# Sixteen TensorE transposes of the identity before tile 0's, with head, dense part and transposes regrouped, in a recommendation tower

## The chip, the cores and the metric

One NeuronCore of one Trainium2 chip runs the whole program. The metric is the device time of one execution in microseconds. The engines are TensorE (PE; PEld is its weight load), VectorE (DVE), ScalarE (ACT), GpSimd (POOL) and SyncE (SP); a name with a q is an engine's queue, which also issues DMAs.

## What is computed

For 512 samples, 39 embedding rows of 16 numbers are gathered from 39 tables. Two layers of a compressed interaction network follow, of which the sums over the 16 dimensions go, with 16 dense inputs, through three dense layers. Cut from the reference:

```python
e = jnp.stack([tbl_0[ids[:, 0]], ..., tbl_38[ids[:, 38]]], axis=1)
for W in (W0, W1):
    h = jnp.einsum('bfd,bqd,hfq->bhd', x0, h, Wr)   # x0 = e, first h = e
    outs.append(h)
z = jnp.sum(jnp.concatenate(outs, axis=1), axis=2)
h = jnp.concatenate([z, dense_ctx], axis=1)
h = jnp.maximum(h @ W_top1 + b_top1, 0.0)
h = jnp.maximum(h @ W_top2 + b_top2, 0.0)
y = h @ W_top3
```

## The kernel before, in words

The batch is four tiles t of 128 samples; a tile is four chunks c of 32 samples, 512 columns of (sample, dimension). Step s = 4t + c. Each engine runs a program written out by hand; semaphores order them.

*Head.* Of the 39 fields, 18 are gathered by POOL with indirect DMAs for every tile (L367). The 21 small ones come for tiles 0 and 1 from an image of their tables in SBUF: PE spreads the ids (`spread`, L700), DVE marks one-hot rows (`mark_rows`, L562), PE looks up (`look_up`, L717, seven a tile, two records to a matmul), DVE selects (`select`, L578 and L583). All of tile 0, then all of tile 1; then DVE writes constants (L655 to L665) and both DVE and ACT repeat x along its fields (L594, L595, L385).

*Tile.* PE transposes x in four rounds of four (`turn_x`, L739). A record of a transpose is one instruction; other f32 matmuls have two. For tile 0 the rounds go to four banks and ACT and DVE copy the first chunk first (`keep_first_quarter`), ACT the rest (`keep_other_quarters`); `pick_fan` (L748) makes two shifted stacks of 39 rows by matmul. For tiles 1 to 3 all rounds go through the bank T; rounds 0 to 2 stand between the groups of the tile's last step, and ACT copies each (L412).

*Step.* Shifted copies of x (`stacks`: three plain ones of 117 rows, two fans of three pieces) are made by nine DMAs on SP's queue (L331 fans, L338 plains), in the order of steps. DVE multiplies them to seven `pairs` tiles n = 0 to 6 (L627); n = 0 to 3 use fan 0, n = 4 to 6 fan 1. PE's layer 1 (L775; L762 in step 0) runs four groups g of seven matmuls. Step 0 uses four banks, SIDE. ACT copies the result (`keep_rows`, L441), PE forms the gram products (`form_gram`, L813, 32-row tiles) with x_diag, which comes from `turn_xcols` (L793) and ACT (L425); ACT and DVE copy the gram banks (L452, L638).

*Between tiles.* After step 4t + 3: `form_gram`, `turn_xcols` of the next tile, and the second layer of this tile (39 matmuls, L829) in two pieces. Then, between the groups of step 4t + 4: `top1` (per quarter m a dense matmul of 16 rows, L842, one with z1, L844, one with z2, L846), `top2` (L866), `top3` (L874), each with ACT's ReLU between. For the last tile these stand alone (L851, L853, L857).

## Time and profile before

| | us |
|---|---|
| median of 3 runs (lowest, highest) | 254.17 (252.94, 256.57) |
| the profiled execution | 254.37 |
| its span, first to last instruction | 252.6 |
| busy: PE, DVE, ACT, POOL | 226.8, 116.1, 51.7, 116.3 |

The span leaves out what lies before the first and after the last instruction. PE's busy time counts pipelined matmuls, so that a high share tells where PE is occupied, not that it runs at its best. A chain of waits follows the execution back from its last instruction.

### The profile page before, as it was taken

To read this page: it belongs to the slowest core of one execution; us is meant where nothing else is said; L and a number is where in the kernel's file an instruction comes from. 1 tells how busy PE (TensorE), PEld (TensorE's weight loads), DVE (VectorE), ACT (ScalarE), POOL (GpSimd) and SP (SyncE) were. 2 spreads that over 40 slices of the span, in tenths; PEclk is the share of its full clock that TensorE was granted. 3 is DMA by queue.
4 is the path that set the end of the run, shared out by engine and by line. 5 is a ranking of instruction groups with operands and counts; after the bars stand their busy time and mean duration, and the time that the engine had idled before them with its cause. 6 is when DMAs were issued, how large, how long until landed. Compare 5 with 4: busy or idle time off the path is not lost.

```text
span 252.6 us, 5182 instructions
## 1 busy us (share of the span) xinstructions
PE 226.8 (90%) x2154; PEld 211.3 (84%) x2154; DVE 116.1 (46%) x213; ACT 51.7 (20%) x122; POOL 116.3 (46%) x122
## 2 busy tenths in 40 slices
PE   3868658999978999999799999997999999997994
PEld 2857656999978988999798989997989899996973
DVE  6698943858511355386104653761035636611000
ACT  0001121043035201221434012113340121222003
POOL 5777777878777787877777781000000000000000
PEclk9996877799979999999999999999999999999999
DMA  6796005665001555540005555400043455000000
GB/s 227 234 376 163 8 8 156 186 185 175 17 10 18 173 167 158 161 128 9 7 9 152 164 166 169 135 3 0 3 136 126 159 160 170 19 3 0 0 3 0
DMA packets 16753, 26.14 MB, mean 103 GB/s; under 512 B 4212, under 2 KB 6697, under 8 KB 16602
## 3 DMA queue, kind: packets, MB, share of 16 engines
q1 hardware_dynamic: 12766, 23.29, 27.9%
q0 software_dynamic: 3648, 0.94, 3.9%
q10 hardware_dynamic: 316, 1.58, 1.7%
q8 instruction: 17, 0.28, 0.5%
q14 instruction: 6, 0.05, 0.1%
HBM read 7.10 MB, written 0.00 MB: 28 GB/s over the span
## 4 chain that ended last, share of the span: by engine, by line
PE 78%; DVE 6%; DMA 5%; issue 3%; ACT 3%; SPq 2%; ACTq 0%; DVEq 0%
PE layer_bank L775 38%; PE tower_bank L829 11%; PE gram_bank L813 7%; PE gram_bank L717 4%; DMA stacks<-x_turned 3%; PE turn_bank L739 2%; DVE chosen L578 2%; DMA image_sb<-image 2%; PE tower_bank L866 2%; PE tower_bank L844 2%; PE tower_bank L842 2%; PE gram_bank L762 2%; SPq L331 1%; PE tower_bank L846 1%; DVE lookup_space L562 1%
## 5 line engine op out<-in xcount | busy, mean ns | idle before, releaser
L367 POOL DMA_INDIRECT x<-tbl,idx x114 | 115.5, 1013 | 35.8 <-issue 34.4
L775 PE MATMUL layer_bank<-w_t,pairs 117*128 117x128 f32 x840 | 102.6, 279 | 0.1
L775 PEld LDWEIGHTS layer_bank<-w_t,pairs 117*128 117x128 f32 x840 | 98.0, 194 | 2.0 <-issue 0.7
L627 DVE TENSOR_TENSOR pairs<-stacks 117x512 f32<-117x512 f32 x90 | 58.2, 687 | 20.5 <-DMA stacks<-x_turned 19.3
L638 DVE COPY lookup_space<-gram_bank 128x320 f32<-128x320 f32 x32 | 14.2, 486 | 60.2 <-PE gram_bank L813 60.2
L829 PE MATMUL tower_bank<-lookup_space,w_t 128*128 128x128 f32 x312 | 36.6, 274 | 2.6 <-DVE lookup_space L638 2.6
L829 PEld LDWEIGHTS tower_bank<-lookup_space,w_t 128*128 128x128 f32 x312 | 35.4, 189 | 3.1 <-issue 2.9
L627 DVE TENSOR_TENSOR pairs<-x_turned,stacks 117x512 f32<-117x512 f32 x15 | 10.3, 689 | 23.0 <-PE layer_bank L775 9.8
L813 PE MATMUL gram_bank<-x_diag,h_rows 32*128 32x80 f32 x512 | 18.1, 278 | 1.4 <-ACT h_rows L441 1.4
L813 PEld LDWEIGHTS gram_bank<-x_diag,h_rows 32*128 32x128 f32 x512 | 15.7, 186 | 3.6 <-ACT h_rows L441 2.2
L452 ACT ACTIVATE lookup_space<-gram_bank 128x320 f32<-128x320 f32 x32 | 12.2, 434 | 28.6 <-PE gram_bank L813 28.6
L441 ACT ACTIVATE h_rows<-layer_bank 128x512 f32<-128x512 f32 x15 | 9.0, 597 | 40.5 <-PE layer_bank L775 40.5
L717 PE MATMUL gram_bank<-image_sb,lookup_space 128*128 128x160 f32 (+1 forms) x84 | 16.4, 380 | 0.7 <-DMA image_sb<-image 0.7
L739 PE MATMUL turn_bank<-ident,x 128*126 128x128 f32 x52 | 8.9, 297 | 8.7 <-ACT x L385 4.5
L717 PEld LDWEIGHTS gram_bank<-image_sb,lookup_space 128*128 128x128 f32 x84 | 16.0, 277 | 0.9 <-DVE lookup_space L562 0.8
L739 PEld LDWEIGHTS turn_bank<-ident,x 128*126 128x126 f32 x52 | 7.1, 191 | 9.4 <-ACT x L385 4.9
L700 PE MATMUL layer_bank<-low,ident 21*128 21x128 bf16 x42 | 5.4, 269 | 7.3 <-DVE lookup_space L562 4.2
L700 PEld LDWEIGHTS layer_bank<-low,ident 21*128 21x128 bf16 x42 | 3.2, 114 | 9.3 <-DVE lookup_space L562 6.2
L425 ACT ACTIVATE x_diag<-turn_bank,own 128x312 f32<-128x312 f32 x16 | 7.9, 556 | 10.5 <-PE turn_bank L793 10.5
L578 DVE TENSOR_TENSOR chosen<-gram_bank,mask 128x480 f32<-128x480 f32 (+3 forms) x14 | 8.5, 605 | 3.1 <-PE gram_bank L717 3.0
L412 ACT ACTIVATE x_turned<-turn_bank 126x512 f32<-126x512 f32 x12 | 7.2, 596 | 12.5 <-PE turn_bank L739 12.5
L583 DVE TENSOR_REDUCE x<-chosen 128x48 f32<-128x480 f32 (+3 forms) x14 | 8.5, 606 | 0.5
(92 smaller groups left out, 135.4 us busy)
## 6 DMA issues: line engine op xcount, KB each, us to landing
stacks<-x_turned SPq DMA_DIRECT2D x48, 234.0 KB
stacks<-x_turned SPq DMA_DIRECT2D x90, 78.0 KB
w_t<-w SPq DMA_DIRECT2D x1, 2496.0 KB, 11.3
x<-tbl,idx POOLq DMA_INDIRECT x114, 2.7
image_sb<-image ACTq DMA_DIRECT2D x1, 880.0 KB, 5.8
image_sb<-image ACTq DMA_DIRECT2D x1, 640.0 KB, 4.1
wt_z<-wt SPq DMA_DIRECT2D x1, 512.0 KB
wt_sb<-wt SPq DMA_DIRECT2D x1, 512.0 KB
```

The source lines that it names most:

```text
L367: nc.gpsimd.indirect_dma_start(out=x2[:, t % 2, f * DIM:(f + 1) * DIM], out_offset=None, in_=tables[f], in_offset=bass.IndirectOffsetOnAxi ...
L441: nc.scalar.activation(h1_rows[:, s % 2, :, :], L[s % 2][:].rearrange("p (g q) -> p g q", q=HID), ACT.Copy).then_inc(rows_kept, 1)
L452: nc.scalar.activation(gram_blocks[:, c, i, :, :], G[i][:, 0:BANK_COLS].rearrange("p (g n) -> p g n", n=SLAB), ACT.Copy).then_inc(gram_kep ...
L578: nc.vector.tensor_tensor(to, lookup_bank(t, l)[:, 0:n * DIM * k].rearrange("p (f d k) -> p f d k", d=DIM, k=k), mask[:, t, f0:f1, 0:k].un ...
L627: nc.vector.tensor_tensor(pairs[0:rows, pair_slot(s, n), :], plain_stack(plain, s, slice(0, rows)), other, ALU.mult).then_inc(pair_formed, 1)
L638: nc.vector.tensor_copy(gram_blocks[:, c, i, :, :], G[i][:, 0:BANK_COLS].rearrange("p (g n) -> p g n", n=SLAB)).then_inc(gram_kept_dve, 1)
L700: last = nc.tensor.matmul(spread_bank(t, i)[:, (f - f0) * P:(f - f0 + 1) * P], ident16[:, f:f + 1].broadcast_to([SMALL, P]), low16[:, t * ...
L717: last = nc.tensor.matmul(lookup_bank(t, l)[:, (f - f0) * each:(f - f0 + 1) * each], onehot[:, f, t * P:(t + 1) * P], image_sb[:, image_at ...
L739: last = nc.tensor.transpose(to[0:TURNED, j * P:(j + 1) * P], rows, ident[:])
L775: last = nc.tensor.matmul(L[s % 2][:, g * P:(g + 1) * P], pairs[0:rows, pair_slot(s, n), g * P:(g + 1) * P], w0_t[0:rows, n, :], start=(n ...
L813: last = nc.tensor.matmul(G[i][:, g * SHARE * XF:(g + 1) * SHARE * XF], h1_rows[rows, s % 2, g, :], x_diag[rows, t % 2, c * GROUPS + g, :, ...
L829: last = nc.tensor.matmul(z2_bank, w1_t[:, f, :], gram[:, :, f, :], start=(f == 0), stop=(f == FIELDS - 1))
```

## The change

*Head.* The constants are written ahead of tile 0's selects. Of tile 1's seven lookups two (LOOK_EARLY) stay in the head; the others go into step 0 on PE, their selects between or behind pairs on DVE (LOOK_LATE). The dense part of top1 is computed once for all 512 samples (`dense_layer`, four matmuls of 512 columns, between tile 1's spreads), its bias added by ACT into `dense_part`; its loads go to the front of SP's queue. Sixteen transposes of the identity (WARM) into a bank that nobody reads stand ahead of tile 0's transposes. Step 0's first plain stack is made by a matmul (`pick_plain`) and an ACT copy; ACT's queue issues the plains of steps 1 to 3.

*Transposes.* For tiles 1 to 3 the four rounds stand together behind the last group of the step, in four banks; ACT copies rounds 0 and 2, DVE 1 and 3. The second half of `turn_xcols` has its own bank. The second layer is one piece.

*Tops.* `top1` has the z1 and z2 matmuls alone; DVE adds `dense_part` in two halves (`sum_top1`, in the chunk of pairs of step 4t + 5, ahead of n = 5), ACT applies the ReLU to halves. `top2` moves to g = 3, `top3` to the next step. For the last tile the z1 part runs ahead of the second layer, and `top2` starts with the first half.

```diff
-TURN_AT = (1, 2, 3)
 TOP1_AT = 1
-TOP2_AT = 2
-Y_AT = 3
-Z2_SPLIT = 10
+TOP2_AT = 3
 DVE_GRAM_AT = 3
+DVE_TOP1_AT = 5
+LOOK_EARLY = 2
+WARM = 16
+LOOK_LATE = {(0, 1): (2,), (0, 2): (3,), (1, 6): (4, 5, 6)}
+PLAIN_ACT = (1, 2, 3)
...
+        PLAIN_BANK = L[1]
         SIDE = (L[0], T, G[0], G[1])
+        ROUNDS = (T, L[0], Z, L[1])
+        DENSE_BANKS = (T, Z)
...
+            late = {2: G[2], 3: G[2], 4: G[3], 5: Z, 6: G[2]}
+            return late[l] if t and l >= LOOK_EARLY else G[(NL * t + l) % 4]
...
+            sp.dma_start(dense_t[:], dense).then_inc(dense_in, 16)
+            sp.dma_start(wt1_d[:], wt1[2 * HID:2 * HID + DENSE, :]).then_inc(dense_in, 16)
+            sp.dma_start(b1_sb[:], b1).then_inc(dense_in, 16)
...
+                if s not in PLAIN_ACT:
+                    for plain in range(1 if s else 2, len(PLAIN)):
+                        sp.dma_start(plain_stack(plain, s, slice(0, ROWS)),
+                                     turned_cols(t, c, slice(PLAIN[plain], PLAIN[plain] + ROWS))
+                                     ).then_inc(stack_in[s % 2][plain - 1], 16)
...
+            def keep_plain():
+                act.wait_ge(plain_done, 1)
+                nc.scalar.activation(plain_stack(1, 0, slice(0, ROWS)), PLAIN_BANK[0:ROWS, :], ACT.Copy
+                                     ).then_inc(plain_kept, 1)
+            def make_plains(s):
+                if s == 1:
+                    act.wait_ge(x_kept, CHUNKS)
+                else:
+                    act.wait_ge(pair_formed, NT * (s - 1))
+                for plain in range(1, len(PLAIN)):
+                    act.dma_start(plain_stack(plain, s, slice(0, ROWS)),
+                                  turned_cols(0, s, slice(PLAIN[plain], PLAIN[plain] + ROWS))
+                                  ).then_inc(stack_in[s % 2][plain - 1], 16)
+            def keep_dense(m):
+                if m == 0:
+                    act.wait_ge(dense_in, 16 * DENSE_LOADS)
+                act.wait_ge(dense_done, m + 1)
+                nc.scalar.activation(dense_part[:, m, :], DENSE_BANKS[m % 2][:], ACT.Identity,
+                                     bias=b1_sb[:, m:m + 1]).then_inc(dense_kept, 1)
...
+            keep_other_quarters(0)
+            keep_plain()
+            for r in range(1, CHUNKS):
                 keep_other_quarters(r)
+            make_plains(1)
+            make_plains(2)
...
+                    if s == 1 and g == 1:
+                        make_plains(3)
                 if c == CHUNKS - 1:
+                    if t + 1 < BTILES:
+                        repeat_fields(t + 1)
                     keep_rows(s)
                     if t + 1 < BTILES:
-                        keep_turned(t + 1, CHUNKS - 1)
+                        for r in ROUNDS_ACT:
+                            keep_turned(t + 1, r)
                     keep_gram(s)
...
+            def keep_turned(t, r):
+                dve.wait_ge(x_turned_done, CHUNKS * t + r + 1)
+                to = x_turned[0:TURNED, t % 2, :].rearrange("p (b d) -> p b d", d=DIM)
+                nc.vector.tensor_copy(to[:, :, 4 * r:4 * r + 4],
+                                      ROUNDS[r][0:TURNED, :].rearrange("p (d b) -> p b d", b=P)
+                                      ).then_inc(x_kept_dve, 1)
+            def sum_top1(t):
+                if t == 0:
+                    dve.wait_ge(dense_kept, M1)
+                dve.wait_ge(top1_done, t + 1)
+                if t:
+                    dve.wait_ge(top1_kept, 2 * t)
+                for half in range(2):
+                    m = slice(2 * half, 2 * half + 2)
+                    other = dense_part[:, m, t * P:(t + 1) * P]
+                    if t == BTILES - 1:
+                        dve.wait_ge(pre_kept, 1)
+                        other = pre_sum[:, m, :]
+                    nc.vector.tensor_tensor(hid1_sum[:, m, :],
+                                            top1_bank(t)[:].rearrange("p (m b) -> p m b", b=P)[:, m, :], other,
+                                            ALU.add).then_inc(top1_summed, 1)
+            def sum_pre():
+                dve.wait_ge(pre_done, 1)
+                nc.vector.tensor_tensor(pre_sum, pre_bank[:].rearrange("p (m b) -> p m b", b=P),
+                                        dense_part[:, :, (BTILES - 1) * P:BTILES * P], ALU.add).then_inc(pre_kept, 1)
...
+            def form_chunk(s):
+                t, c = divmod(s - 1, CHUNKS)
+                for n in range(NT):
+                    if s >= 3 and c < CHUNKS - 1 and c and n == DVE_GRAM_AT:
+                        keep_gram(s - 2)
+                    if t and c == 0 and n == DVE_TOP1_AT:
+                        sum_top1(t - 1)
+                    if s < STEPS:
+                        form_pairs(s, n)
+                    for l in LOOK_LATE.get((s, n), ()):
+                        select(1, l)
+            form_chunk(0)
...
+                if t and l == 2:
+                    pe.wait_ge(x_kept, CHUNKS)
+                elif t and l in (3, 6):
+                    pe.wait_ge(selected, NL + (3 if l == 3 else 4))
+                elif t and l == 4:
+                    pe.wait_ge(pair_formed, 4)
+                elif t and l == 5:
+                    pe.wait_ge(pair_formed, NT)
+                elif at >= 4:
...
+            def dense_layer(m):
+                if m == 0:
+                    pe.wait_ge(dense_in, 16 * DENSE_LOADS)
+                if m >= 2:
+                    pe.wait_ge(dense_kept, m - 1)
+                last = nc.tensor.matmul(DENSE_BANKS[m % 2][:], wt1_d[:, m * P:(m + 1) * P], dense_t[:],
+                                        start=True, stop=True)
+                last.then_inc(dense_done, 1)
...
+            def top1_z1(bank, last):
+                for m in range(M1):
+                    done = nc.tensor.matmul(bank[:, m * P:(m + 1) * P], wt1_z[:, 0, m * P:(m + 1) * P],
+                                            gram[:, :, FIELDS, :], start=True, stop=True)
+                done.then_inc(last, 1)
             def top1(t):
                 if t == 0:
                     pe.wait_ge(small_in, 16 * SMALL_LOADS)
+                pe.wait_ge(z2_kept, t + 1)
+                bank = top1_bank(t)
+                for m in range(M1):
+                    cols = slice(m * P, (m + 1) * P)
+                    if t < BTILES - 1:
+                        nc.tensor.matmul(bank[:, cols], wt1_z[:, 0, cols], gram[:, :, FIELDS, :],
+                                         start=True, stop=False)
+                    last = nc.tensor.matmul(bank[:, cols], wt1_z[:, 1, cols], z2_sb[:],
+                                            start=(t == BTILES - 1), stop=True)
+                last.then_inc(top1_done, 1)
...
+                if i < M1:
+                    dense_layer(i)
+            for l in range(LOOK_EARLY):
                 look_up(1, l)
+            pe.wait_ge(onehot_done, NS * LOOK_TILES)
+            pe.wait_ge(ident_done, 1)
+            for _ in range(WARM):
+                nc.tensor.transpose(L[1][:, 0:P], ident[:], ident[:])
             for r in range(CHUNKS):
                 turn_x(0, r)
...
+                        for r in range(CHUNKS):
+                            turn_x(t + 1, r)
                     form_gram(s)
                     if t + 1 < BTILES:
                         turn_xcols(t + 1, 0)
-                        second_layer(t, 0, Z2_SPLIT)
                         turn_xcols(t + 1, 1)
-                        second_layer(t, Z2_SPLIT, FIELDS)
+                        second_layer(t)
             last_tile = BTILES - 1
...
+            pe.wait_ge(gram_kept_act, TILES_R // 2 * STEPS)
+            pe.wait_ge(gram_kept_dve, TILES_R // 2 * STEPS)
+            top1_z1(pre_bank, pre_done)
+            second_layer(last_tile)
```

PE, from the last gram product but one to the second layer, at a change of tile (turn_bank is T, x in SBUF, gram_bank the four gram banks). Before:

```order
L813 MATMUL gram_bank<-x_diag,h_rows 128x80 x16
L739 MATMUL turn_bank<-ident,x 126x128 x4
L775 MATMUL layer_bank<-w_t,pairs 128x128 x7
L739 MATMUL turn_bank<-ident,x 126x128 x4
L775 MATMUL layer_bank<-w_t,pairs 128x128 x7
L739 MATMUL turn_bank<-ident,x 126x128 x4
L775 MATMUL layer_bank<-w_t,pairs 128x128 x7
L739 MATMUL turn_bank<-ident,x 126x128 x4
L813 MATMUL gram_bank<-x_diag,h_rows 128x80 x16
L793 MATMUL turn_bank<-ident,x_turned 128x39 x8
L829 MATMUL tower_bank<-lookup_space,w_t 128x128 x10
L793 MATMUL turn_bank<-ident,x_turned 128x39 x8
```

And now:

```order
L1002 MATMUL gram_bank<-x_diag,h_rows 128x80 x16
L958 MATMUL layer_bank<-w_t,pairs 128x128 x21
L898 MATMUL turn_bank<-ident,x 126x128 x4
L898 MATMUL layer_bank<-ident,x 126x128 x4
L898 MATMUL tower_bank<-ident,x 126x128 x4
L898 MATMUL layer_bank<-ident,x 126x128 x4
L1002 MATMUL gram_bank<-x_diag,h_rows 128x80 x16
L979 MATMUL turn_bank<-ident,x_turned 128x39 x8
L979 MATMUL layer_bank<-ident,x_turned 128x39 x8
L1020 MATMUL tower_bank<-lookup_space,w_t 128x128 x39
```

The rounds of transposes moved behind layer 1's groups, and turn_xcols no longer parts the second layer.

PE from tile 1's spreads to tile 0's transposes (low and ident are the ids and a one-row selector, image_sb the tables). Before:

```order
L717 MATMUL gram_bank<-image_sb,lookup_space 128x160 x11
L700 MATMUL layer_bank<-low,ident 128x128 x21
L717 MATMUL gram_bank<-image_sb,lookup_space 128x128 x10
L717 MATMUL gram_bank<-image_sb,lookup_space 128x160 x11
L739 MATMUL turn_bank<-ident,x 126x128 x4
L739 MATMUL gram_bank<-ident,x 126x128 x12
L748 MATMUL gram_bank<-x_turned,fan_pick 117x512
L748 MATMUL tower_bank<-x_turned,fan_pick 117x512
```

And now:

```order
L926 MATMUL turn_bank<-dense_t,wt_d 128x512
L837 MATMUL layer_bank<-low,ident 128x128 x4
L926 MATMUL tower_bank<-dense_t,wt_d 128x512
L837 MATMUL layer_bank<-low,ident 128x128 x5
L866 MATMUL gram_bank<-image_sb,lookup_space 128x128 x8
L1086 MATMUL layer_bank<-ident 128x128 x16
L898 MATMUL turn_bank<-ident,x 126x128 x4
L898 MATMUL gram_bank<-ident,x 126x128 x12
L907 MATMUL gram_bank<-x_turned,fan_pick 117x512
L915 MATMUL layer_bank<-x_turned,plain_pick 117x512
```

Dense matmuls came between the spreads, five of the lookups left, and the identity's transposes came in.

DVE, in the chunks of pairs of steps 4 and 5 (hid_sum, new, takes the sum with dense_part). Before:

```order
L638 COPY lookup_space<-gram_bank 128x4x80 x4
L627 TENSOR_TENSOR pairs<-x_turned,stacks 117x512
L627 TENSOR_TENSOR pairs<-stacks 117x512 x5
L627 TENSOR_TENSOR pairs<-stacks 78x512
L627 TENSOR_TENSOR pairs<-x_turned,stacks 117x512
L627 TENSOR_TENSOR pairs<-stacks 117x512 x5
L627 TENSOR_TENSOR pairs<-stacks 78x512
```

And now:

```order
L711 TENSOR_TENSOR pairs<-x_turned,stacks 117x512
L711 TENSOR_TENSOR pairs<-stacks 117x512 x5
L711 TENSOR_TENSOR pairs<-stacks 78x512
L711 TENSOR_TENSOR pairs<-x_turned,stacks 117x512
L711 TENSOR_TENSOR pairs<-stacks 117x512 x4
L749 TENSOR_TENSOR hid_sum<-tower_bank,dense_part 128x256 x2
L711 TENSOR_TENSOR pairs<-stacks 117x512
L711 TENSOR_TENSOR pairs<-stacks 78x512
L711 TENSOR_TENSOR pairs<-x_turned,stacks 117x512
L711 TENSOR_TENSOR pairs<-stacks 117x512 x2
L722 COPY lookup_space<-gram_bank 128x4x80 x2
```

Two sums stand between the fifth and the sixth pair of step 5, behind pairs that wait for that step's stacks.

## Rows read from the trace of the kernel before

**Rows 1.** the page's second part: granted clock of TensorE in 40 slices, in tenths.

```profile
PEclk9996877799979999999999999999999999999999
```

**Rows 2.** chain of waits, head: start us, us, engine, tile and line.

```profile
26.62 0.43 DVE chosen L578
...
33.33 0.39 DVE x L594
33.92 1.11 PE turn_bank L739 x4
35.03 2.53 PE gram_bank L739 x12
...
50.25 1.66 PE layer_bank L775 x14
```

**Rows 3.** timeline, head: start us, us, engine, line; idle before and what ended it.

```profile
9.79 0.69 DVE L578 TENSOR_TENSOR chosen<-gram_bank,mask 128x512 f32<-128x512 f32 x1 [2.05 <-PE gram_bank L717]
...
13.99 2.27 SPq L315 DMA_DIRECT2D b_sb<-b  x1
...
19.29 0.39 PE L700 MATMUL layer_bank<-low,ident 21*128 21x128 bf16 x4 [2.80 <-DVE lookup_space L562]
...
26.78 0.72 ACT L385 ACTIVATE x<-x 128x624 f32<-128x624 f32 x1 [6.84 <-DMA x<-tbl,idx]
...
38.02 1.08 PE L748 MATMUL gram_bank<-x_turned,fan_pick 39*117 39x512 f32 x2 [0.48 <-DVE x_turned L602]
```

**Rows 4.** windows: length, busy PE, PEld, DVE, ACT, POOL; clock, DMA share, GB/s.

```profile
33.50:34.00 0.50, 0.08 (x1) 0.09 (x1) 0.36 (x2) 0.00 (x0) 0.50 (x1) 0.96 0.17 15
34.00:34.50 0.50, 0.50 (x3) 0.50 (x4) 0.00 (x0) 0.00 (x0) 0.50 (x1) 0.50 0.00 0
...
37.00:37.50 0.50, 0.50 (x3) 0.19 (x1) 0.07 (x1) 0.00 (x0) 0.20 (x2) 0.63 0.00 0
...
40.50:41.00 0.50, 0.50 (x6) 0.50 (x4) 0.00 (x0) 0.00 (x0) 0.41 (x1) 0.79 0.68 160
```

**Rows 5.** chain of waits, changes of tile, tile 0 first, then tile 1.

```profile
72.02 2.99 PE layer_bank L775 x14
...
123.02 0.31 issue
...
124.42 0.71 PE turn_bank L739 x4
...
126.69 0.44 PE turn_bank L739 x4
127.13 1.56 PE layer_bank L775 x14
...
130.73 0.61 ACT h_rows L441
...
132.65 0.34 issue
...
133.62 2.47 PE tower_bank L829 x20
...
144.95 0.41 PE tower_bank L842 x2
...
146.00 0.41 PE tower_bank L842 x2
```

**Rows 6.** timeline, tile 1 to tile 2: SyncE's queue and DVE.

```profile
131.84 2.33 SPq L331 DMA_DIRECT2D stacks<-x_turned  x3
...
142.40 1.89 DVE L627 TENSOR_TENSOR pairs<-stacks 117x512 f32<-117x512 f32 x3 [0.17 <-DMA stacks<-x_turned]
...
148.27 1.89 DVE L627 TENSOR_TENSOR pairs<-stacks 117x512 f32<-117x512 f32 x3 [0.56 <-DMA stacks<-x_turned]
```

**Rows 7.** chain of waits, tail.

```profile
241.87 0.41 PE turn_bank L851 x2
...
245.41 0.45 PE layer_bank L857 x4
```

More of the change, by code:

```diff
@@ L259, in turned_cols, with cols_bank @@
             return x_turned[rows, t % 2, c * COLS:(c + 1) * COLS]
+        def cols_bank(t, half):
+            return L[0] if t and half else T
         def plain_stack(plain, s, rows):
@@ L273, in fan_loads, with plain_loads @@
             return BLOCKS * (s // 2 + (s % 2))
+        def plain_loads(plain, s):
+            return s // 2 + 1 - (1 if plain == 1 and s % 2 == 0 else 0)
         def pair_at(s, n):
@@ L669, in _ @@
             keep_first_quarter(3)
-            for n in range(NT):
-                form_pairs(0, n)
+            def form_chunk(s):
[8 more added lines that the diff above has]
+                    for l in LOOK_LATE.get((s, n), ()):
+                        select(1, l)
+            form_chunk(0)
             for s in range(STEPS):
@@ L888, in _ @@
             pick_fan(0)
+            pick_plain()
             pick_fan(1)
```

236 lines of the change are left out of this document (127 added, 109 removed).

## Prediction

> **What bounds the kernel now.** I read the page first, then the chain of waits, then the timeline of the head and of one change of tile. The page's slices are to show where TensorE (PE) had which clock [rows 1]. The span is 252.6 us; the profiled execution took 254.37, 1.77 more, and the median of the runs shown is 254.17. Page averages hide two regimes, and the chain shows them [rows 2]. Until about 34 us the chain runs over VectorE (DVE): the one-hot lookups of both first tiles are finished before tile 0 is transposed at 33.92, and step 1 begins at 50.25. From there on PE sets the pace, and what is not work on PE is short holes at the changes of tile.
>
> The head in detail [rows 3]: DVE waits 2.05 us for the first lookup, then it is the engine that everything waits for. The gathered rows of tile 0 are there at 26.78, so nothing but DVE keeps tile 0 from starting then. TensorE's granted clock is read from the windows [rows 4]: it is at 1.00 (2.4 GHz) while PE stands idle before 33.9, falls to 0.50 (1.2 GHz) with the first transposes, is back between 37.0 and 37.5, and falls again at about 40.8, just after matmuls of 39 rows.
>
> At the change from tile 1 to tile 2 the chain [rows 5] has three holes: 123.02 to 124.42 (ScalarE (ACT) copies a gram bank, then the repeat of x, then PE may transpose), 0.61 at 130.73 (h_rows), 132.65 to 133.62 (gram copies before the second layer). Together 3.0 us. Tile 0 has these and a stretch at the lower clock: 14 matmul records take 2.99 instead of 1.56.
>
> **The change, part by part.** All sums start from the profiled execution, 254.4.
>
> *Head, up to tile 0's transposes.* Five of tile 1's seven selects leave the path: with the small copies behind them (x_diag's ones, ident_twice, fan_pick) they fill the chain from 26.62 to 33.33, 6.7 us [rows 2]. The copies, about 1 us of this, move into DVE's 2.05 us wait [rows 3], with one more for plain_pick; hidden there, some 1.3 us if that wait were gone. So 33.92 - 6.7 = 27.2, and the gather allows it: ACT's repeat, 26.78 + 0.72, ends at 27.50. Against it stand the four dense matmuls put between tile 1's spreads. Each has 512 columns as the fan picks have, about 1.0 us [rows 3]. PE stands 2.80 us idle before the second group of spreads, which takes two of them; the other two stand between groups that DVE consumes every 0.65 us, and each delays them by 0.4. That gives 28.0 with the clock up. The clock is the doubt: these matmuls have 16 rows, and 39-row matmuls did not keep it up [rows 4]. If it is down, the last two dense matmuls take 2 us each, and the sixteen lookup records left 3.4 instead of 1.8: 29.2 to 30.2. The sixteen warm transposes cost 0.11 each, 1.8 us, at 2.4 GHz (four take 0.44, rows 5), 0.21 each, 3.4 us, at 1.2 GHz (twelve take 2.53, rows 2); they start about 23.5 and end before the repeat of x does, so they are covered by DVE; without that cover they cost their length. The three small loads go ahead of the image's wait on SyncE's queue; they share the DMA engines with the image, and I give them nothing to 0.3 us. I take 28.3, a gain of 5.6.
>
> *From there to step 1.* Before, 50.25 - 33.92 = 16.3 us. After, with the clock up: transposes 1.8 instead of 3.64; quarter copies 0.5; picks 1.0 each, and the plain stack now comes from the second pick and an ACT copy instead of a DMA. But that ACT copy goes ahead of quarters 1 to 3, and the first step waits for three quarters: it begins 5.9 us after the transposes. Then it runs hand in hand with DVE, whose queue now holds select, pair, select, pair: tile of four matmuls 0.9 (14 records take 1.56, rows 5), lookup 0.45, select 0.86 (two of 0.43, rows 2), pair 0.65, second select 1.3 (480 columns, an estimate from the 0.86 of 256), four pairs 2.6, last tile 0.9 with what lies between, 8.2 us; then three lookups of 160 columns on PE, 16 records of 0.14, 2.2. 5.9 + 8.2 + 2.2 = 16.3, no gain. With the clock down in the first step some 2.6 more. Half of it: 17.6. Step 1 begins at 28.3 + 17.6 = 45.9, 4.3 us earlier. Ends: 44.3 (all up) and 50.0 (transposes from 30.2, clock down to the end of the picks).
>
> *Steps 1 to 3.* The three late selects on DVE (3.6 us) lie beside PE's steps. ACT now issues DMAs between its two x_diag copies; at 0.78 us each (three take 2.33, rows 6) form_gram(0) waits some 0.4 more. Loss 0.4.
>
> *Change of tile.* All four transposes now follow the last group into four banks, and DVE takes two of the copies. The first hole goes, since the repeat of x runs beside three groups of layer 1. The second is covered by the transposes (3 x 0.44 against an h_rows copy of 0.61). The third is covered by turn_xcols (2 x 0.62). What is late next is the stacks of the next tile. Before, SyncE starts them at 131.84, 1.1 after layer 1's end; after, it waits for DVE's second copy: four transposes 1.77, 0.2 to DVE, 0.7 copy, that is 2.7 after layer 1's end E. DVE's last three pairs start 10.6 after the first issue and take 1.89 [rows 6]: E + 15.2. PE starts the step at E + 13.1 (1.8 transposes, 1.1 grams, 1.2 turn_xcols, 39 matmuls of 0.23) and wants the last pair six matmuls on, at E + 14.4: 0.8 lost. And a new wait: the dense sum stands on DVE behind pair 4 of the following step. That pair starts 16.4 after the first issue [rows 6]; with the pair, the sum's halves (about 0.45 each for 256 columns, estimated between a third of 1.89 for 512 columns and ACT's copies) and the ReLU it is E + 21.2 when PE may start the second top layer. PE is there at E + 20.4 (13.1 + 0.8, three groups of 1.56, top1's 1.8). Behind PE's wait stand the third group's layer 1 and the third top layer, so another 0.8 goes. Net per change: 3.0 - 1.6 = 1.4.
>
> *Dense part.* Per tile, eight 16-row records leave, and each turn of rows costs its neighbour too: from 144.95 to 146.00 one quarter takes 1.05 [rows 5], without the dense pair it is two pairs of 0.22, 0.45. 4 x 0.6 = 2.4 us for tiles 0 to 2, as far as the stacks leave it: the last paragraph counted PE's arrival with it removed. Sum for tiles 1 and 2: 1.4 + 2.4 = 3.8, less an estimated 0.4 for copies that now stand further from layer 1's end: 3.4 each. Tile 0 has 1.4 more at the lower clock, which goes with the hole that let it fall: 4.8. Together 11.6.
>
> *Tail.* Before, four dense and four first-half pairs follow the second layer (241.87 to 245.41) [rows 7]; the first halves now run ahead of it (0.9), the dense is gone, the second halves wait 0.6 for z2. 0.9 + 0.6 against 3.54: 2.0 gained; then DVE sums, two ReLUs and a split second layer take what four ReLUs and the second top layer took, within an estimated 0.3.
>
> Sum: 254.4 - 4.3 + 0.4 - 11.6 - 2.0 = 236.9, **237**.
>
> **A rule weighed.** Row: from 33.92 on PE does nothing but sixteen transposes, after 4 us of idleness, and the clock is up between 37.0 and 37.5 [rows 4]. The Trainium skill, "TensorE: Matmul & The Clock Gate", Part 4: PE-mode transpose, says that the full clock "doesn't engage" for transposes, since they don't count as busy in the same way. By that rule the warm transposes would hold nothing and the time would be that of the second rival; by the row they work. The measurement decides for the row, here with a chance left for the rule.
>
> **Rivals.**
> (a) *The stacks don't limit.* If the DMA queue, freed of the plains of steps 1 to 3 and of DVE's waits, delivers as PE goes, the 1.6 us lost at each change and the 0.4 are saved, 6.0, and the first step at full clock gives 1.3: 230. For it: DVE's pairs wait for single DMAs, not all. Against: at two changes PE stands exactly at those pairs.
> (b) *The warm transposes hold nothing.* They run at 0.21 each, tile 0 starts at 30.2, its transposes and the first step run at 1.2 GHz, step 1 starts at 50.0: head gain 0.2, total 241. For it: the fall at 40.8 behind busy PE. Against: the rise at 37.
> (c) *ACT's queue.* Its nine DMA issues take not 0.78 but the 2.27 us that one issue on SyncE took while the queue was full [rows 3]: 9 x 1.5 = 13.4 us before the first h_rows copies: 250.5, no difference that can be told. Against: at 40.5 the DMA share is 0.68 [rows 4], so no queue is full.
> (d) *Slower.* PE is left at 1.2 GHz. Each change of tile now puts sixteen transposes of x, the 32-row grams and the sixteen of turn_xcols in one stretch of 4 us, none of it layer 1. If the clock falls there and does not return, a step's 56 records of layer 1 take 12.5 instead of 6.2 us (four times 1.56). Slower than before by 2% it decides from 17.4 + 5 = 22.4 us lost, that is 45 us of work at the lower clock, about one tile of four: 260. For it: the falls at 33.9 and 40.8. Against: 0.9 or more in every slice from the thirteenth on [rows 1].
>
> **How the numbers follow.** Forecast 0.52, (a) 0.25, (b) 0.16, (c) 0.05, (d) 0.02. A measurement of this kernel tells about 2% from no change. The forecast, (a) and (b) are all faster by more: 0.93; (c) is within: 0.05; (d) slower: 0.02. The range reaches from (a) to a little beyond (b): 228 to 244.
>
> **What would show it.** Right: the first transpose of x at 27.5 to 29; clock 1.00 there; step 1 at 44 to 48; no hole ahead of the transposes at changes of tile, instead PE idle of about 0.8 in the first layer 1 group (waiting for DVE pairs) and ahead of the second top layer (waiting for ACT's ReLU); a top1 quarter of 0.45; y about 2 us sooner after the second layer. Wrong: transposes after 31, step 1 at 50 or later, a wait of ACT on its own DMAs, or DVE pairs later than 16 us after layer 1's end.

## The result, and the profile after

The changed kernel takes 245.76 us, the median of 4 runs (242.85 to 247.01); the kernel before took 254.26 beside it (252.94 to 256.57). The ratio is 0.958, with a 95% interval of 0.944 to 0.971: faster, as forecast, but 8.8 us above the forecast of 237.0 and 1.8 above the upper end of the range. Medians are over all runs, while ratios leave out runs that stood over 1.5% above the fastest of their kernel. The four runs spread with the mean granted clock that each of them got: 242.85 us at 0.965, 244.64 at 0.958, and 246.88 and 247.01 at 0.944. The profiled execution is the one of 246.88, with a span of 245.1; the steps below are measured in it, so they show the clock's losses nearly at their largest.

TensorE's (PE's) granted clock on the page of the kernel after, to be held against [rows 1]:

```profile
PEclk9995685999999998899999999999999979999799
```

A slice is 6.1 us. The head, low in slices 4 to 8 before, still has two falls (18 to 28 us, 35 to 42 us). The fall of tile 0's change of tile (slice 12 before) is gone, and three are new: behind the first change of tile (97 to 100 us, slices 16 and 17), behind the third (196 to 199) and in the tail (226 to 230). The windows of the kernel after show where the dips begin and end (length; busy PE, PEld, DVE, ACT, POOL; clock, DMA share, GB/s):

```profile
18.00:18.50 0.50, 0.00 (x0) 0.00 (x0) 0.47 (x2) 0.50 (x2) 0.25 (x1) 0.77 0.48 202
18.50:19.00 0.50, 0.00 (x0) 0.00 (x0) 0.50 (x2) 0.50 (x2) 0.50 (x1) 0.50 1.17 483
28.00:28.50 0.50, 0.50 (x4) 0.50 (x4) 0.20 (x2) 0.44 (x1) 0.50 (x1) 0.50 0.20 17
28.50:29.00 0.50, 0.50 (x7) 0.50 (x6) 0.50 (x1) 0.00 (x0) 0.20 (x2) 0.99 0.00 0
...
35.00:35.50 0.50, 0.50 (x2) 0.00 (x0) 0.00 (x0) 0.50 (x2) 0.29 (x1) 0.84 0.63 217
35.50:36.00 0.50, 0.42 (x1) 0.00 (x0) 0.43 (x1) 0.50 (x2) 0.50 (x1) 0.50 0.83 217
42.00:42.50 0.50, 0.50 (x6) 0.50 (x5) 0.04 (x1) 0.00 (x0) 0.39 (x1) 0.83 0.76 207
97.00:98.00 1.00, 1.00 (x7) 1.00 (x7) 0.00 (x0) 0.00 (x0) 0.69 (x2) 0.50 0.68 203
226.00:228.00 2.00, 2.00 (x13) 2.00 (x14) 0.65 (x1) 0.00 (x0) 0.00 (x0) 0.62 0.00 0
```

0.50 is 1.2 GHz, 1.00 is 2.4. The chain of waits of the kernel after shows what the dips in head and tail cost (start us, us, engine, tile and line), as [rows 2] and [rows 7] did for before:

```profile
20.05 1.81 PE turn_bank L926 x2
...
22.30 1.81 PE tower_bank L926 x2
...
24.64 3.73 PE gram_bank L866 x16
...
30.40 0.71 PE turn_bank L898 x4
31.10 1.33 PE gram_bank L898 x12
...
50.47 1.56 PE layer_bank L958 x14
...
225.85 1.46 PE layer_bank L1027 x8
227.31 10.02 PE tower_bank L1020 x78
```

Tile 0's transposes (L898) start at 30.40 and run at full clock; what delays them are two dense matmuls at 1.81 and sixteen lookup records in 3.73, all at 1.2 GHz. Step 1 (L958) begins at 50.47, against 50.25 before: the head gained nothing, though 4.3 us had been forecast for it. The timeline of the kernel after at the first change of tile (start, us, engine, line, tiles; idle before and what ended it):

```profile
74.46 0.60 PE L898 MATMUL turn_bank<-ident,x 128*126 128x128 f32 x4
...
78.56 8.95 PE L1020 MATMUL tower_bank<-lookup_space,w_t 128*128 128x128 f32 x78
87.36 1.97 PE L958 MATMUL layer_bank<-w_t,pairs 117*128 117x128 f32 x14
89.16 0.39 PE L1040 MATMUL tower_bank<-lookup_space,wt_z 128*128 128x128 f32 x2
...
90.95 3.29 PE L958 MATMUL layer_bank<-w_t,pairs 117*128 117x128 f32 x28
94.93 0.75 DVE L749 TENSOR_TENSOR hid_sum<-tower_bank,dense_part 128x256 f32<-128x256 f32 x2
96.18 3.26 PE L1053 MATMUL tower_bank<-hid,wt_sb 128*128 128x128 f32 x16 [1.94 <-ACT hid L540]
```

Between layer 1's last matmul (74.62 on the chain) and `top2` (L1053) PE now has no hole: the three of [rows 5] are gone, and top1's four quarters take 90.95 - 89.16 = 1.79 us, where before they went from 144.95 to 149.17 on the chain, 4.22. One hole is new: `top2` waits 1.94 us for the ReLU, which waits for the sum at 94.93. The chain of waits shows what the sum waited for, a stack's DMA, since it stands in DVE's queue behind a pair that needs this stack:

```profile
91.30 2.73 DMA stacks<-x_turned
...
94.93 0.43 DVE hid_sum L749
```

Behind the hole `top2` runs mostly at half clock (3.26 us; 2.05 at the second change, where the clock held behind a wait of 1.78).

### The profile page after: what moved, and what is told of

It is laid out like the page before. It is cut to its first block, busy times and chain, and to the rows that moved or that the text cites. A ratio compares the mean times of both kernels' runs of the same rounds, so it can differ in the third digit from the quotient of the medians.

```text
span 245.1 us, 5202 instructions
## 1 busy us (share of the span) xinstructions
PE 224.4 (92%) x2148; PEld 209.4 (85%) x2148; DVE 123.6 (50%) x229; ACT 49.0 (20%) x113; POOL 119.6 (49%) x122
## 4 chain that ended last, share of the span: by engine, by line
PE 66%; SPq 16%; DMA 6%; DVE 5%; issue 4%; ACT 2%; ACTq 0%; DVEq 0%
PE layer_bank L958 35%; SPq L376 10%; SPq L384 6%; PE gram_bank L1002 6%; PE gram_bank L866 5%; PE tower_bank L1020 4%; DMA stacks<-x_turned 3%; PE tower_bank L1053 3%; DMA image_sb<-image 3%; DVE chosen L657 2%; PE gram_bank L939 1%; ACT hid L540 1%; PE layer_bank L898 1%; PE layer_bank L939 1%; DVE x_turned L730 1%
## 5 line engine op out<-in xcount | busy, mean ns | idle before, releaser
L413 POOL DMA_INDIRECT x<-tbl,idx x114 | 118.7, 1041 | 35.8 <-issue 34.4
L958 PE MATMUL layer_bank<-w_t,pairs 117*128 117x128 f32 x840 | 102.2, 280 | 0.1
L958 PEld LDWEIGHTS layer_bank<-w_t,pairs 117*128 117x128 f32 x840 | 97.9, 194 | 2.2 <-issue 0.7
L1020 PEld LDWEIGHTS tower_bank<-lookup_space,w_t 128*128 128x128 f32 x312 | 36.6, 195 | 0.3
L711 DVE TENSOR_TENSOR pairs<-x_turned,stacks 117x512 f32<-117x512 f32 x15 | 10.4, 691 | 22.6 <-DMA stacks<-x_turned 14.6
L866 PE MATMUL gram_bank<-image_sb,lookup_space 128*128 128x128 f32 (+1 forms) x78 | 15.2, 366 | 1.1 <-DMA image_sb<-image 1.1
L866 PEld LDWEIGHTS gram_bank<-image_sb,lookup_space 128*128 128x128 f32 x78 | 14.3, 264 | 1.4 <-DVE lookup_space L641 1.2
L837 PEld LDWEIGHTS layer_bank<-low,ident 21*128 21x128 bf16 x42 | 3.9, 125 | 11.0 <-DVE lookup_space L641 4.6
L1053 PE MATMUL tower_bank<-hid,wt_sb 128*128 128x128 f32 x48 | 7.9, 332 | 5.6 <-ACT hid L540 5.6
L1053 PEld LDWEIGHTS tower_bank<-hid,wt_sb 128*128 128x128 f32 x48 | 7.1, 235 | 6.2 <-ACT hid L540 6.2
L657 DVE TENSOR_TENSOR chosen<-gram_bank,mask 128x480 f32<-128x480 f32 (+3 forms) x13 | 7.8, 601 | 6.5 <-PE gram_bank L866 6.3
L730 DVE COPY x_turned<-layer_bank 126x512 f32<-126x512 f32 x6 | 4.1, 691 | 13.4 <-PE layer_bank L898 13.4
L641 DVE TENSOR_SCALAR lookup_space<-layer_bank,row_f 128x512 f32<-128x512 f32 (+1 forms) x12 | 7.7, 679 | 3.1 <-PE layer_bank L837 3.0
```

What stands on the lines that cost most here:

```text
L413: nc.gpsimd.indirect_dma_start(out=x2[:, t % 2, f * DIM:(f + 1) * DIM], out_offset=None, in_=tables[f], in_offset=bass.IndirectOffsetOnAxi ...
L657: nc.vector.tensor_tensor(to, lookup_bank(t, l)[:, 0:n * DIM * k].rearrange("p (f d k) -> p f d k", d=DIM, k=k), mask[:, t, f0:f1, 0:k].un ...
L711: nc.vector.tensor_tensor(pairs[0:rows, pair_slot(s, n), :], plain_stack(plain, s, slice(0, rows)), other, ALU.mult).then_inc(pair_formed, 1)
L866: last = nc.tensor.matmul(lookup_bank(t, l)[:, (f - f0) * each:(f - f0 + 1) * each], onehot[:, f, t * P:(t + 1) * P], image_sb[:, image_at ...
L958: last = nc.tensor.matmul(L[s % 2][:, g * P:(g + 1) * P], pairs[0:rows, pair_slot(s, n), g * P:(g + 1) * P], w0_t[0:rows, n, :], start=(n ...
L1020: last = nc.tensor.matmul(z2_bank, w1_t[:, f, :], gram[:, :, f, :], start=(f == 0), stop=(f == FIELDS - 1))
```

## The experiments

Four of the kernels below ran on one chip, then four on another occasion, then three, each time beside the kernel before (medians 254.97, 256.61 and 254.89 us).

| run | median us (lowest to highest) | ratio to before, 95% interval |
|---|---|---|
| same_again | 243.69 (238.82 to 245.22) | |
| no_warm | 244.61 (242.57 to 248.29) | 0.956, 0.950 to 0.962 |
| sum_early | 235.78 (232.38 to 237.66) | 0.920, 0.914 to 0.927 |
| tall_picks | 240.98 (239.98 to 242.36) | 0.948, 0.943 to 0.952 |
| sum_tall | 233.85 (233.10 to 235.08) | 0.916, 0.909 to 0.922 |
| sum_tall_dense | 232.67 (231.26 to 233.38) | 0.910, 0.904 to 0.916 |
| sum_tall_dense_plain | 231.85 (231.07 to 232.77) | 0.907, 0.901 to 0.913 |
| sum_tall_early | 243.62 (243.31 to 248.89) | 0.954, 0.946 to 0.961 |
| best_again | 231.47 (230.66 to 232.55) | 0.910, 0.905 to 0.916 |
| best_no_warm | 234.12 (233.74 to 234.80) | 0.921, 0.916 to 0.925 |
| best_tail_fill | 230.60 (230.23 to 231.14) | 0.907, 0.902 to 0.911 |

**The changed kernel once more (same_again).** No edit.

> The changed kernel itself, as the measure for the runs beside it. Theory A (the head gains nothing, because the granted clock falls behind matmuls of few rows): step 1 begins near 50 us again, with the clock at 0.50 during part of step 0. Theory B (the profile of the changed kernel was an odd one and the head does gain): step 1 begins at 44 to 47 us. Time 243 to 247 us under A, below 242 under B.

Its six runs had mean clocks of 0.986 (238.82, 238.91), 0.972 (242.87) and 0.958 to 0.965 (244.51 to 245.22). The median lies in theory A's range and the two fastest runs in theory B's, so both kinds of run occur. The profiled one is the fastest; its clock falls once, at 20.6 us, and holds from 27.4 us on, through the same 39-row picks behind which it fell in the profile above:

```profile
34.00:36.00 2.00, 1.36 (x5) 0.45 (x4) 0.81 (x2) 1.71 (x4) 1.39 (x3) 1.00 0.70 222
```

This is the kernel nearly as forecast. Its chain goes from the first transpose of x at 29.79 to step 1 at 47.49, 17.70 us (forecast 17.6), and from there to layer 1's last end at 216.51, 169.0. Before, that stretch took 230.01 - 50.25 = 179.8; the forecast's steps, 0.4 more and 11.6 less, make it 168.6. Its timeline has the wait for ScalarE (ACT) all the same:

```profile
87.77 3.29 PE L958 MATMUL layer_bank<-w_t,pairs 117*128 117x128 f32 x28
92.66 2.05 PE L1053 MATMUL tower_bank<-hid,wt_sb 128*128 128x128 f32 x16 [1.60 <-ACT hid L540]
```

So with the clock held the chain's lengths come out near the forecast's, and this run is within 2 us of it (238.82 against 237.0); most of what the other runs take more goes with a lower clock. Whether waits or shapes (matmuls with few rows) let the clock fall, the next runs ask.

**Without the warm transposes (no_warm).**

```diff
-WARM = 16
+WARM = 0
```

> The sixteen transposes of the identity are left out, nothing else. Theory A (they lie in the wait for the repeat of x, which DVE ends at 30.3 us, and the lookups ahead of them already bring the clock up): tile 0's transposes start within 0.3 us of where they did and the time is within 1 us of the changed kernel. Theory B (they hold the clock through DVE's last two selects): without them tile 0's transposes run at 0.21 us each instead of 0.11 and the time rises by 1.5 to 3 us. Theory C (they are in the way): 0.5 to 2 us less.

The median is 0.9 above same_again, inside either's spread: no verdict from the times. The windows show a mechanism: PE stands idle, then the transposes of x start at full clock, and the clock falls under them and stays down through the picks and the first step:

```profile
28.00:30.00 2.00, 0.14 (x1) 0.17 (x2) 1.62 (x4) 0.00 (x0) 1.43 (x2) 1.00 0.07 11
30.00:32.00 2.00, 2.00 (x14) 2.00 (x15) 0.01 (x1) 0.94 (x3) 1.41 (x2) 0.68 0.04 6
...
42.00:44.00 2.00, 2.00 (x10) 2.00 (x10) 1.04 (x3) 0.00 (x0) 1.69 (x2) 0.50 0.78 176
44.00:46.00 2.00, 1.59 (x12) 1.40 (x10) 1.23 (x3) 0.00 (x0) 1.39 (x3) 0.91 0.70 188
```

Step 1 begins 22.9 us after the first transpose there (29.86 to 52.74). The question is asked again below, in a kernel whose head otherwise holds the clock.

**The sum three pairs earlier (sum_early).** DVE adds the dense part behind pair 1 instead of pair 4.

```diff
-DVE_TOP1_AT = 5
+DVE_TOP1_AT = 2
```

> DVE's dense sum stands ahead of pair 2 of step 4t+5 instead of ahead of pair 5; the same work. Theory A (PE waits 1.9 us for the second top layer at each of three changes of tile, because the sum stands behind pairs that wait for DMAs, and the idleness lets the clock fall there): the wait goes at all three, the clock stays at 1.00 there, and the time falls by 6 to 9 us against the changed kernel. Theory B (the stacks' DMAs set the pace of these steps anyway, and the wait moves to layer 1 of the next step): less than 2 us.

The median falls by 7.9 us. Part of this is that few runs of same_again held the clock: between the fastest runs of both, at clocks of 0.985 and 0.986, it is 238.82 - 232.38 = 6.4. The timeline shows the wait gone, PE is busy without a break:

```profile
90.95 3.29 PE L958 MATMUL layer_bank<-w_t,pairs 117*128 117x128 f32 x28
91.23 0.76 DVE L749 TENSOR_TENSOR hid_sum<-tower_bank,dense_part 128x256 f32<-128x256 f32 x2 [0.35 <-PE tower_bank L1042]
...
94.08 1.95 PE L1053 MATMUL tower_bank<-hid,wt_sb 128*128 128x128 f32 x16
```

From tile 0's end of layer 1 to tile 1's it is 74.87 to 120.85, 45.98 us; in same_again 71.65 to 119.53, 47.88, both at full clock. That is 1.90 less, about the wait's length. Over the three tiles it is 138.9 us (74.87 to 213.75) against 144.9 (71.65 to 216.51), 6.0 less, where same_again's three waits are 1.60, 2.20 and 1.81. That is nearly all of the 6.4 between the fastest runs; what the medians show beyond it goes with the clocks of the other runs. The stacks are the same in both kernels: the wait came from the sum's place in DVE's queue, behind pairs that wait for them.

**Picks of full height (tall_picks).** The weights of the three picks get zero rows, 126 instead of 39, and take all rows of x; the outputs are the same.

```diff
...
-                                        turned_cols(0, 0, slice(0, FIELDS)), start=True, stop=True)
+                                        turned_cols(0, 0, slice(0, TURNED)), start=True, stop=True)
...
```

> The three pick matmuls of tile 0 get 126 rows instead of 39, the added weights being zeros (two memsets on DVE at the start); columns, results and number of matmuls stay. Theory A (matmuls of few rows do not hold the clock): the clock stays at 1.00 from tile 0's transposes into step 0, which ends 2 to 4 us earlier; time 2 to 4 us less. Theory B (the clock fell in step 0 for PE's short idle stretches there, or by chance of the moment): no difference beyond 1 us.

The median falls by 2.7 us, and the windows from 32 to 50 us all read 1.00, though the picks do no other work than before:

```profile
34.00:36.00 2.00, 2.00 (x6) 0.64 (x4) 0.69 (x1) 0.59 (x2) 1.39 (x3) 1.00 0.46 140
36.00:38.00 2.00, 1.36 (x11) 1.17 (x11) 0.69 (x1) 1.15 (x4) 1.54 (x2) 1.00 0.43 116
```

By the times alone this is not shown: the ranges overlap, and the two best runs of same_again, where the clock held with 39 rows, are faster still. What speaks for theory A is the count over all profiles. With 39 rows the clock fell during or just behind the picks in three (before, the changed kernel, sum_early) and held in one (same_again); in no_warm it was down already. With 126 rows it fell there in none of the eight profiles of this document. So padding makes the good case the rule rather than better. The remaining losses in this profile lie at the dense matmuls (20 to 30 us) and behind the second wait for `top2` (142 to 147 us).

**Both (sum_tall).**

> The sum with the dense part stands behind pair 1 instead of pair 4, and the weights of the three picks are padded with zero rows to 126 rows; outputs are the same. Theory A (two separate losses, each a stretch in which TensorE's clock fell): the gains add, 243.7 - 7.9 - 2.7 = 233.1 us, 232 to 234.5, and step 1 begins 17.5 us after the first transpose of x with the clock at 1.00 through step 0. Theory B (one loss seen twice: the clock falls less often whenever anything keeps PE busier): no more than the better of both, 235 to 236.5.

233.85, in the range of theory A. The ratio, 0.909 to 0.922, overlaps that of sum_early, 0.914 to 0.927, so it is the profile that shows the second gain: from the first transpose of x to step 1 it takes 17.7 us (30.90 to 48.59) with the clock at 1.00, in sum_early 20.2 (30.52 to 50.72) with a fall at 35 us. The two losses are separate. What is left is the head; its windows:

```profile
18.00:20.00 2.00, 0.38 (x4) 0.21 (x4) 1.97 (x5) 1.67 (x3) 1.50 (x2) 0.82 0.91 384
20.00:22.00 2.00, 2.00 (x6) 0.78 (x5) 1.14 (x2) 0.00 (x0) 1.39 (x3) 0.50 0.94 380
```

**The dense part at full height too (sum_tall_dense).** Its operands get 112 zero rows.

```diff
...
-        dense_t = sb("dense_t", [DENSE, BATCH])
+        dense_t = sb("dense_t", [P, BATCH])
...
-        wt1_d = sb("wt1_d", [DENSE, TOP1])
+        wt1_d = sb("wt1_d", [P, TOP1])
...
```

> As sum_tall, and the operands of the dense part's four matmuls are padded with zero rows from 16 to 128 rows; outputs are the same. Theory A (the clock falls at about 18 to 20 us because matmuls of 16 rows don't keep it up): the clock stays at 1.00 from 18 to 28 us, the last two dense matmuls take 1.0 instead of 1.81 us, the sixteen lookup records 2.0 instead of 3.7, the first transpose of x starts at 28.0 to 28.8 instead of 30.4, and the time falls by 1.5 to 2.2 us against sum_tall. Theory B (it falls because PE stands idle while VectorE marks rows and selects): the clock falls at 18 to 21 us as before, first transpose at 30 or later, no gain (-0.3 to +0.6).

Theory A in the profile, though PE still stands idle for 1.34 us there (1.62 in sum_tall):

```profile
18.00:20.00 2.00, 0.74 (x2) 0.00 (x0) 1.97 (x5) 1.99 (x3) 1.39 (x3) 1.00 1.03 435
20.00:22.00 2.00, 1.92 (x11) 0.96 (x12) 1.45 (x4) 0.44 (x2) 1.45 (x2) 1.00 0.91 375
```

The length of that idle stretch does not decide: in the seven profiles with 16 rows it is 0.96 to 1.80 us, and in all of them the clock falls during it or within 1 us behind it; in the five with 128 rows it is 0.60 to 1.42 us, and the clock falls in none. The last dense matmuls take 1.06 each, and the chain has the first transpose of x at 28.70 and step 1 at 46.39, 0.4 and 0.5 later than the forecast's 28.3 and 45.9, with the clock held from end to end. Of the 2.2 us that this gains in the head the median shows 1.2, a little under theory A's range.

**The plain stack's copy last (sum_tall_dense_plain).** ACT copies quarters 1 to 3 first.

```diff
-            keep_other_quarters(0)
-            keep_plain()
-            for r in range(1, CHUNKS):
+            for r in range(CHUNKS):
                 keep_other_quarters(r)
+            keep_plain()
```

> As sum_tall_dense, and ScalarE copies the first plain stack after quarters 1 to 3 instead of before them. Theory A (ScalarE's wait for the plain pick holds the first step up): the wait of some 2.6 us on ScalarE goes, the first step begins at the second pair and not at the third quarter, and the time falls by 0.4 to 1.5 us against sum_tall_dense. Theory B (the first step is bound by VectorE's chain of selects and pairs, and the third pair needs that plain stack): less than 0.3 us either way, since what the step gains at its start it loses at its third tile.

0.8 us less by the medians, within what theory A gave, but the intervals overlap. In the profile, transposes to step 1 take 28.89 to 45.71, 16.8 us instead of 17.7: 0.9 less.

**All lookups back in the head (sum_tall_early).** As sum_tall, with LOOK_EARLY = 7 and nothing in LOOK_LATE.

> As sum_tall, but all seven lookups of tile 1 stand in the head again, none in step 0. Theory A (moving five lookups out of the head gains because VectorE's selects then lie beside other work): the first transpose of x starts 5 to 6 us later (35.5 to 36.5), and of this the first step gives back 1.3 + 0.9 us of selects and 2.2 us of lookups, so step 1 begins 1 to 2.5 us later, and the time is 1 to 2.5 us longer than sum_tall. Theory B (step 0 runs hand in hand with VectorE, so the selects cost the same there as in the head): step 1 begins within 0.7 us of that of sum_tall, and the time is the same within 0.7 us.

9.8 us slower, and both theories fell. The chain of waits from the transposes to step 1:

```profile
36.25 0.71 PE turn_bank L902 x4
...
41.34 1.16 ACT x_turned L448 x3
42.51 0.76 SPq L377
...
45.78 2.85 SPq L377
...
48.67 4.61 DMA stacks<-x_turned
53.30 0.70 DVE pairs L714
...
54.05 1.99 PE layer_bank L960 x6
56.04 1.00 PE turn_bank L981 x8
```

Step 0 takes less time here, but step 1 cannot use it: its stacks are issued when ACT has copied x's quarters, and the one that DVE waits for last lands 10.8 us after that (42.51 to 53.30). The late lookups of the changed kernel lie in this wait, so all that leaves the head is gained: in sum_tall the first transpose of x comes 5.35 us earlier (30.90 against 36.25), and the first group of step 1 ends 5.9 us earlier (50.15 against 56.04). Behind PE's waits for that stack's pairs the clock is at 0.50 from 51 to 64 us (turn_xcols, L981, takes 1.00 instead of 0.62), and until `form_gram(0)` another 3.8 us are lost: 64.61 against 54.90 in sum_tall.

**The best so far, with and without warm transposes (best_again, best_no_warm), and with the tail filled (best_tail_fill).** The first is sum_tall_dense_plain again. The second sets WARM to 0. The third adds transposes of the identity in two holes of the tail:

```diff
...
+                    else:
+                        fill(4)
                     form_gram(s)
...
+            fill(8)
             pe.wait_ge(gram_kept_act, TILES_R // 2 * STEPS)
...
```

> sum_tall_dense_plain once more, as the yardstick of the two kernels beside it: 231.0 to 232.8 us, with step 1 at 45.5 to 46.5 us.

> As best_again without the sixteen transposes of the identity. Theory A (with the picks and the dense part padded, nothing ahead of tile 0 lets the clock fall, so the transposes are idle weight that VectorE covers): the same within 0.6 us. Theory B (PE's gap of some 3 us between the last lookup and the first transpose of x lets the clock fall, and the sixteen transposes fill it): the clock falls to 0.50 at 27 to 31 us, the transposes of x and the picks take twice their time for 4 us or more, and the kernel is 2 to 5 us slower than best_again.

> As best_again with identity transposes in two holes of the tail, four (0.44 us) while PE waits for the last rows of layer 1 (0.69 us before) and eight (0.88 us) while it waits for the gram copies (1.10 us before); nobody reads them. Theory A (the clock of the tail falls in many runs behind these holes, at a cost of 1.6 us as in the profiled run of sum_tall_dense_plain): all runs lie at the low end, 230.5 to 231.5, and the median falls by 0.5 to 1.2 us. Theory B (it falls for another reason, such as the 32-row gram products): the same within 0.4 us.

Without the warm transposes the kernel is 2.65 us slower, and the runs don't overlap. The windows of best_again, with the transposes:

```profile
30.00:32.00 2.00, 1.53 (x8) 0.94 (x8) 0.58 (x2) 1.73 (x5) 1.63 (x2) 1.00 0.09 8
214.00:216.00 2.00, 2.00 (x21) 2.00 (x20) 0.00 (x0) 0.00 (x0) 0.00 (x0) 1.00 0.00 0
```

Those of best_no_warm:

```profile
28.00:30.00 2.00, 1.32 (x9) 1.35 (x10) 0.47 (x2) 0.38 (x2) 1.39 (x3) 0.86 0.09 13
30.00:32.00 2.00, 1.73 (x9) 1.33 (x7) 0.52 (x2) 1.04 (x3) 1.70 (x2) 0.50 0.09 8
32.00:34.00 2.00, 1.79 (x4) 0.95 (x5) 0.41 (x2) 0.87 (x2) 1.39 (x3) 0.79 0.20 48
212.00:214.00 2.00, 1.05 (x8) 1.08 (x9) 0.81 (x2) 0.68 (x2) 0.00 (x0) 0.94 0.00 0
214.00:216.00 2.00, 2.00 (x12) 2.00 (x11) 0.69 (x1) 0.00 (x0) 0.00 (x0) 0.50 0.00 0
```

Theory B's fall is there, shorter than foreseen: most of the last twelve transposes and part of the first pick run at half clock, and step 1 begins at 46.67 in the timeline, with the warm transposes at 45.28, both from a first transpose of x at 28.6 to 28.7. This is 1.4 us. PE's idle time ahead of that transpose is 3.59 us without the warm transposes and 1.69 with them. The same fall is in no_warm, the other profile without them, and in none of those that have them. The other part of the 2.84 us between the two profiled executions (234.00, 231.16) is the tail's fall, which best_again's profile doesn't have: 22.2 us from layer 1's end against 20.5. What the tail's fall has to do with warm transposes is open: of the six runs without them one had a mean clock of 0.993 instead of 0.985 and was no faster (234.71).

With the tail's holes filled the median falls by 0.9, as theory A has it, and all six runs lie within 0.9 us. The same stretch of best_tail_fill:

```profile
214.00:216.00 2.00, 2.00 (x20) 2.00 (x19) 0.00 (x0) 0.00 (x0) 0.00 (x0) 1.00 0.00 0
```

That does not show theory A. best_again's window reads 1.00 as well, the tail takes 20.5 us in both profiles, the ranges of the two kernels overlap, and five of six runs against four of six had a mean clock of 1.000. In the eleven profiles of the new kernels without the filling, the tail's clock fell in four and held in seven, behind the same waits; one profile with it cannot tell. What of the 0.9 us comes from the filling is open.

This is the fastest kernel of the study: 230.6 us, 0.907 of before, where the changed kernel stands at 0.958.

## Why the prediction was right, and where it was wrong

The sign was right, and for the reasons given at the changes of tile and in the tail; the head, forecast at 4.3 us, gave nothing. The time was 8.8 us off, outside the range, and "step 1 at 50 or later", named as a sign of being wrong, came true. In the profiled execution the miss is 246.88 - 236.9 = 10.0 us, and it lies in three places: step 1 at 50.47 instead of 45.9 (4.6); from there to layer 1's last end, 222.94, 172.5 us instead of 168.6 (3.9); from there to the end of the span 22.2 us, where the 22.6 of before less 2.0 make 20.6 (1.6). With the clock held, in same_again, the last two take 169.0 and 20.5.

*Tile 0's transposes.* Forecast 28.3, or 29.2 to 30.2 if the clock is down; 30.40. The mechanism stood in the text, both prices with it (2 us for a dense matmul, 3.4 for the sixteen lookup records; 1.81 and 3.73 on the chain). The step that failed is the choice between them: I took the warm value although 16-row matmuls were named as the doubt. The clock fell there in all seven profiles with 16 rows and in none of the five with 128. With padded operands the start is 28.70. Five selects off the path, constants in DVE's wait, the gather not in the way: all held.

*From there to step 1.* 17.6 was right as a number (17.70 in same_again and in sum_tall_dense) and wrong as a sum. I had made it of 16.3 warm plus half of 2.6; with the clock up all along it is 17.7, and with it down 20.1 in the changed kernel, 22.9 in no_warm. So the half of 2.6, put in for a low clock, covered by luck a warm sum that was 1.4 too short. The term that was too small is the stretch beside DVE: 8.2 in the sum, 9.6 in same_again (35.76 to 45.32), whose second late lookup, 1.07 us on the chain at 38.39, is missing among the terms. And the reason to pay for the five late lookups at all was only half seen: "no gain" holds against the kernel before, but sum_tall_early shows that without them step 1 waits for its stacks, 10.8 us behind ACT's copies.

*Change of tile.* The three holes are gone, as forecast. Of the 1.6 us set against them, the 0.8 at the pairs hardly appeared (layer 1's first group takes 1.97 with its waits, against 1.73 in sum_early), so PE came to `top2` earlier and waited longer: 1.94 us where 0.8 stood. The start of `top2` follows layer 1's end by 21.6 us (74.62 to 96.18), forecast 21.2. The sum was right (169.0 in same_again, 168.6 forecast). The step that failed is that the wait was priced at its own length. In the changed kernel the clock falls behind it at two of three tiles: `top2` takes 3.26 and 2.58 instead of 2.05, and layer 1's group behind it 2.19 and 2.86 instead of 1.73. Rival (d) had the place wrong: in the changed kernel the clock stays at 1.00 through the transposes, grams and `turn_xcols` of all three changes, and falls behind the wait.

*Dense part.* 4.22 - 1.79 = 2.4 us per tile: as forecast. *Tail.* The 2.0 us are there in same_again (20.5 where 20.6 was forecast). In the changed kernel's profile the clock fell behind waits of 0.69 and 1.10 us, and `second_layer`'s 78 records take 10.02 instead of 8.72.

*Rivals.* (a) Its 230 did not come, since the stacks were on the chain to `top2`. But they need not be: sum_early takes 45.98 us for the tile with the same stacks, once the sum stands elsewhere in DVE's queue. (b) The warm transposes do hold the clock: best_no_warm and no_warm lack them and lose it at about 30 us, and no profile with them loses it there. The rise in the changed kernel, where they begin at 1.2 GHz at 28.15 and the clock is at 0.99 in the window from 28.50, is no proof beside this, because lookups had kept PE busy ahead of it, and in no_warm the clock rises at 27 us, while PE does nothing but lookups. The rise under transposes alone is that of [rows 4], at 37.0 to 37.5 in the kernel before. These rows speak against the rule of the Trainium skill that the prediction weighed ("TensorE: Matmul & The Clock Gate", Part 4: PE-mode transpose, by which the full clock doesn't engage for transposes). This rival's times in the head, 30.2 and 50.0, nearly came out (30.40 and 50.47), but for another reason, the 16-row and 39-row matmuls; its total of 241 was still 4.8 short. (c) ACT's DMA issues took 0.80 us in the median of nine, near the 0.78 assumed. (Its total, 236.9 + 13.4, is 250.3, not 250.5.)

## What to carry to other kernels

A wait on TensorE can cost more than its length. Twelve waits for `top2` (1.3 to 2.2 us) are in the profiles of the changed kernel, same_again, no_warm and tall_picks; behind four of them the clock fell, and `top2` took 2.58 to 3.45 us instead of 2.05. The length did not decide: the clock held behind the longest, 2.20, and fell behind one of 1.64. Where the profile's windows show the clock at 0.50, look for a wait or a matmul with few rows just ahead of it. Matmuls with few rows can be padded with zeros to full height at hardly any cost in their own time: at full clock a pick takes 0.86 us with 39 and with 126 rows, a dense matmul 1.07 with 16 and 1.12 with 128 in the timelines. In the profiles here the clock fell at none of the padded matmuls. A sum for another engine's next step belongs as early in its engine's queue as its operand is ready, not behind work that itself waits for DMAs.

## What had not been expected of the hardware

The clock fell while PE had hardly been idle: in the changed kernel at 35.0 to 35.5 us with PE busy 0.50 of 0.50, behind three picks of 39 rows. In other runs of the same program it held there, as same_again's profile shows. With 126 rows, of which 87 are zeros in the weights, the same three picks take the same time, and the clock held in every profile; so it did with 112 zero rows in the dense part, across idle stretches of up to 1.42 us, where with 16 rows it was lost across 0.96. Few rows of that kind are not needed for a fall: the kernel before has no dense matmuls in its head, and the clock fell there at 20 us too, behind an idle stretch of 2.80 us [rows 3]. The clearest pair is no_warm and best_no_warm: in both it falls at about 30 us under the transposes of x; with 39-row picks behind them it is still at 0.50 at 44 us with PE busy throughout 38 to 44, with 126-row picks it is back at 1.00 from 34 us on. It also fell behind waits as short as 0.69 and 1.10 us with 1.18 us of 32-row products between them, in four profiles and not in seven others with the same waits; what decides between them stays open. Runs of one program thus differ by up to 2.7% (same_again, 238.82 to 245.22, at mean clocks of 0.986 and 0.958). A small spread does not mean that the clock held: best_no_warm's runs lie within 0.5%, best_tail_fill's within 0.4%, and the profile of the first has two falls.
